# Constant matmuls on TensorE ahead of the first input and in the first attention block

## The chip, the cores and the metric

The kernel runs on one core of a Trainium2 chip. The metric is the device time of one execution in microseconds. The profiler records one more execution with all instructions; its span runs from the first instruction to the last.

## The reference

The input x is 16 images of 96 channels and 16 x 16 points. Three layers follow one another; cut to what matters here:

```python
# 1: masked convolution, then a recurrence down the 16 rows
h = conv(x, w_i2s * mask)                       # input part of all gates
for each row:                                   # lax.scan
    s = conv1d(_h, w_s2s) + h_row
    o, f, i, g = split(sigmoid(s), 4)
    c = f * c + i * g
    _h = o * tanh(c)
x = x + conv1x1(out_h, w_skip * mask) + b_skip
# 2: attention over the 256 points of an image, 6 heads of 16
t = tokens(x)
t = t + attention(layernorm(t), Wq, Wk, Wv, Wp, bp)   # causal softmax
# 3: four experts of 96 -> 384 -> 96 with gelu, the best two by a softmax gate
t = t + experts(layernorm(t), gate_w, w1, b1, w2, b2)
```

## The kernel before

Each engine has a program of its own, and semaphores order them. There are two stages.

**The recurrence.** Rows are worked in half steps `m` (a row of 8 images each, 32 in all). For a half step TensorE adds an input part (`input_part`, line 896) and a state part (`state_part`, lines 907 and 908) in one PSUM bank, and makes the skip product of an earlier half step (`skip`, line 915). ScalarE takes the sigmoid of the gates (line 500), VectorE updates the cell (lines 659 to 662), ScalarE takes its tanh (line 506), and VectorE writes the hidden state twice (lines 672 and 673) and adds a skip product to x (line 678). The state part of half step `m` needs the hidden state of `m - 2`. TensorE begins with the input parts of the first four half steps, as soon as the masked input weights (`w_dve`, line 632) and the first rows of x (`x_in[0]`) are there. VectorE masks the skip weights (line 635) when the recurrent weights have arrived, ahead of its first cell update.

**The attention and expert blocks.** The 4096 tokens are worked in 8 blocks of 512 (two images). A block has ten attention units (`UNITS`, some heads of one tile of 128 queries against 128 or 256 keys). For a unit TensorE makes the scores (`scores`, lines 999, 1001 and 1004, the last one adding the causal mask), VectorE the row maximum (`row_max`, line 735), ScalarE the exponentials with their sums (line 551), VectorE the reciprocal (line 741), GpSimd scales the probabilities (line 435), TensorE transposes them (`probs_t`, line 1015), VectorE or ScalarE copies them back (line 484), and TensorE multiplies the values (`values`, line 1036). In TensorE's program of a block, unit `j` comes with the scores of unit `j + 2` ahead of it. In all blocks but the first the expert products of the block before (`expert_out`, line 1057) are put in between. During units 1 and 4 the tokens of the next block are turned and normalised (`tokens_first`, line 959, `channels_first`, line 965).

**Between the stages.** The first block's queries and keys are projected, split into a high and a low part and laid out by DMAs (`load_queries`, line 311, `load_keys`, line 330). Meanwhile VectorE splits the expert weights (lines 646 to 653). TensorE's first scores wait for the keys. `keep_clock(count)` (line 943) multiplies constants (the identity and the mask, bf16, 128 x 384) into a bank that nobody reads then; it stands at several places between the stages and once late in the first block.

Of the kernel before, what the change touches and what calls it, by code (L numbers as in the profile page):

```python
# [22 lines left out]
BF16 = mybir.dt.bfloat16  # L23
# [41 lines left out]
def hybrid_kernel(nc, x, w_input, w_state, b_skip, wq, wk, wv, wp, bp,  # L65
                  gate_w, gate_b, w1, b1, w2, b2, ident, ident_bf, causal_bf, lower, out):
    with ExitStack() as ctx:
        def sb(name, shape, dt=F32):
            return ctx.enter_context(nc.sbuf_tensor(name, shape, dt))
# [4 lines left out]
        def sem(name):  # L74
            return ctx.enter_context(nc.semaphore(name))
# [13 lines left out]
        wskm_sb = wst_sb[:, 4 * GATE_M + C:]  # L89
        LOW, UP = slice(0, FEAT), slice(64, GATE_M)  # L90
        bsk_sb = sb("bsk_sb", [C, 1])
        wraw = sb("wraw", [C, 2 * C + 128])
        whi = sb("whi", [C, 2 * C + 128], F32R)
        wlo = sb("wlo", [C, 2 * C + 128], F32R)
# [81 lines left out]
        S = [bank("S0"), bank("S1")]  # L176
# [72 lines left out]
        kbd_in = [[sem(f"kbd_in{a}{g}") for g in range(2)] for a in range(2)]  # L249
        y_out = sem("y_out")  # L250
        kbd_in_first = sem("kbd_in_first")
        zeroed = sem("zeroed")
        w_dve = sem("w_dve")
        w_act = sem("w_act")
# [366 lines left out]
        @block.vector  # L621
        def _(dve):
            V = nc.vector
            steps = [0]

            def setup_step(ins):
# [4 lines left out]

            setup_step(V.tensor_tensor(wi_sb[:, 1], wi_sb[:, 1], wim_sb[:], ALU.mult))  # L632

# [245 lines left out]
        def _(pe):  # L879
            mm = nc.tensor.matmul  # L880
# [36 lines left out]
            def half_step(m, q, row, fresh=False, more=True):  # L917
# [3 lines left out]
                if more:  # L921
                    input_part(m + 2, (q + 2) % 4, row + 1)

            pe.wait_ge(w_dve, 1)
            pe.wait_ge(x_in[0], 16)
            for m in range(4):
# [13 lines left out]
            def keep_clock(count):  # L940

                for _ in range(count):
                    mm(F[0][:, 0:HG[0] * TT], idb_sb[:], causal_sb[:], start=True, stop=True)
# [37 lines left out]
            def scores(n, u):  # L981
                a, t, h0 = UNITS[u]
                nh, nk, s = HG[t], TT * (t + 1), 2 * a + t
                if u >= 2:
                    pe.wait_ge(exp_done, NU * n + u - 1)
                elif u == 0:
                    pe.wait_ge(qlo_done, n + 1)
                    pe.wait_ge(klo_done, n + 1)
                if u < 2:
                    queries_taken(pe, n, u)  # L990
                if t == 0:
                    keys_taken(pe, n, a, h0 // 3)
                dst = S[u % 2][:, 0:nh * nk].rearrange("p (h k) -> p h k", k=nk)
                ts = slice(s * TT, (s + 1) * TT)
                for g in range(h0 // 3, (h0 + nh - 1) // 3 + 1):
                    i0, i1 = max(h0 - 3 * g, 0), min(h0 + nh - 3 * g, 3)
                    d = dst[:, 3 * g + i0 - h0:3 * g + i1 - h0]

                    mm(d, q_st[:, g, ts], k_bd[:, a, 0, g, i0:i1, 0:nk], start=(3 * g + i0 == h0), stop=False,  # L999
                       skip_group_check=True)  # L1000
                    mm(d, q_st[:, g, ts], k_bd[:, a, 1, g, i0:i1, 0:nk], start=False, stop=False,  # L1001
                       skip_group_check=True)

                mm(dst[:, :, nk - TT:nk], idb_sb[:], causal_sb[:, 0:nh, :], start=False, stop=True, skip_group_check=True  # L1004
                   ).then_inc(scores_ready, 1)

            def probs_t(n, u, first=False):
                pe.wait_ge(scaled, NU * n + u + 1)
                if u:
                    pe.wait_ge(pt_done, NU * n + u)  # L1010
                elif not first:
                    pe.wait_ge(x2lo_done, n)
                t = UNITS[u][1]
                for i in range(HG[t] * (t + 1)):
                    last = nc.tensor.transpose(T[:, i * TT:(i + 1) * TT], p_sb[:, u % 3, i * TT:(i + 1) * TT], id_sb[:])  # L1015
                last.then_inc(pt_ready, 1)
# [27 lines left out]
            def expert_out(n, parts):  # L1044

                for s, c in parts:
                    dst = L2[s]
                    if c == 0:
                        if s == 3:
                            pe.wait_ge(comb, 16 * n + 8)  # L1050
                        else:
                            pe.wait_ge(gelu_done, NCH * n + last_chunk(dst) + 1)
                        mm(dst[:, 0:E * C], ones2[:], b2hl[:], start=True, stop=False, skip_group_check=True)
                    if s == 0:
                        pe.wait_ge(gelu_done, NCH * n + c + 1)
                    e = c // CPE
                    last = mm(dst[:, e * C:(e + 1) * C], hid[:, c, s * TT:(s + 1) * TT], w2_sb[:, c],  # L1057
                              start=False, stop=(c == NCH - 1), skip_group_check=True)
                    if c == NCH - 1:
                        last.then_inc(y_ready, 1)  # L1060
# [26 lines left out]
            def body(n, first=False, last=False):  # L1087
                tail = [divmod(i, NCH) for i in range(SPB * NCH - TAIL, SPB * NCH)]
                for j in range(NU):
                    if j:  # L1090
                        if j + 2 < NU:
                            scores(n, j + 2)
                        if not first:
                            expert_out(n - 1, out_parts(j))
                        for u in VALUES_AT.get(j, ()):
                            values(n, u, first)
                    else:
                        start = [] if first else out_parts(0)
                        expert_out(n - 1, start[:NCH])
                        scores(n, 2)  # L1100
                        expert_out(n - 1, start[NCH:])
                    probs_t(n, j, first)
                    if j == EARLY_T0 and not last:
                        pe.wait_ge(v_done, n + 1)
                        tokens_first(n + 1)
                    if j == EARLY_XT and not last:
                        pe.wait_ge(t1_done, 4 * n + 1)
                        channels_first(n + 1)
                    for s in range(SPB - 1):
                        if j == TILE_END[s] + 1:  # L1110

                            if last:
                                if s:
                                    pe.wait_ge(t1_done, 4 * n + s)
                                else:
                                    pe.wait_ge(v_done, n + 1)
                            elif s == 0:
                                pe.wait_ge(t0_done, n + 2)
                            elif s == 1:
                                pe.wait_ge(x1lo_done, n + 2)  # L1120
                            else:
                                pe.wait_ge(t1_done, 4 * n + s)
                            project_out(n, s)
                if not last:
                    pe.wait_ge(exp_done, NU * n + NU)
                    project_q(n + 1)
                for u in VALUES_AT[NU]:
                    values(n, u, first)
                if not last:
                    project_k(n + 1)  # L1130
                pe.wait_ge(t1_done, 4 * n + 3)
                project_out(n, SPB - 1)
                if not first:
                    expert_out(n - 1, tail[0:TAIL_EARLY])
                if first:
                    keep_clock(16)
                pe.wait_ge(xh2_done, 4 * n + 4)
                pe.wait_ge(pt_done, NU * n + NU)
                for s in range(SPB):
                    ins = nc.tensor.transpose(T[0:C, s * TT:(s + 1) * TT], xh2[:, s], id_sb[:])  # L1140
                ins.then_inc(x2t_ready, 1)
                if not first:
                    expert_out(n - 1, tail[TAIL_EARLY:])
                if first:
                    pe.wait_ge(w_dve, W_ALL)
                pe.wait_ge(x2hi_done, n + 1)
                expert_hidden(n, range(0, 3), first)
                pe.wait_ge(t1_done, 4 * n + 4)
                route_logits(n)
                expert_hidden(n, range(3, 9), first)  # L1150
                if not last:
                    scores(n + 1, 0)
                expert_hidden(n, range(9, NCH), first)
                if not last:
                    pe.wait_ge(route_dve, GATE_STEPS * n + 1)
                    project_v(n + 1)
                    scores(n + 1, 1)
# [13 lines left out]
            for dst, cols, ready in ((S[1], slice(C, 2 * C), k_ready), (S[0], slice(0, C), q_ready)):  # L1171
                mm(dst[0:C, :], whi[:, cols], x1lo[:], start=False, stop=True).then_inc(ready, 1)
            project_v(0)
            keep_clock(16)
            scores(0, 0)
            keep_clock(3)
            scores(0, 1)
# [79 lines left out]
```

## Time and profile before

| | |
|---|---|
| median of the runs | 439.53 us (three runs: 439.33, 439.53, 440.49) |
| profiled execution, its own time | 441.85 us |
| profiled execution, span | 439.9 us |
| mean granted TensorE clock | 0.987 |
| busy: TensorE, VectorE, ScalarE, GpSimd | 94%, 60%, 57%, 34% |

The span is shorter than the execution's own time by what lies ahead of the first and behind the last instruction. Shares of busy time are means over both stages. A granted clock of 1.00 is TensorE at 2.4 GHz, 0.50 at 1.2 GHz.

### The profile page before, as it was taken

What the parts mean: (1) busy time and instruction counts of PE and PEld (TensorE: products, weight loads), DVE (VectorE), ACT (ScalarE), POOL (GpSimd) and SP (SyncE); (2) the same over time, 40 slices, a digit from 0 to 9 for tenths busy, and PEclk for the clock granted to TensorE, in tenths of its full rate; (3) what the DMA queues carried; (4) which work ended last, traced back from release to release, by engine and by line L of the source; (5) the groups of instructions that cost most, each with busy time, mean ns of one, the idle gap of its engine ahead of it and who ended that gap; (6) DMA issues with size and microseconds to landing.
All of it is one profiled execution on the core that took longest, in us unless ns stands there. A gap on an engine that the chain in (4) does not pass through costs nothing.

```text
span 439.9 us, 10654 instructions
## 1 busy us (share of the span) xinstructions
PE 412.5 (94%) x3226; PEld 346.7 (79%) x3226; DVE 264.9 (60%) x888; ACT 252.1 (57%) x701; POOL 147.7 (34%) x313
## 2 busy tenths in 40 slices
PE   4999999788899999999999999999999999999896
PEld 4999996455578878877887788788877887788686
DVE  2799998457416861785287538744863586267415
ACT  2333333356487648765865596568656764876380
POOL 6000000625513632462156305531543254236200
PEclk9999999969999999999999999999999999999999
DMA  8600000210021012101210120022002100210000
GB/s 185 168 0 0 0 0 19 63 30 17 9 60 44 3 34 53 39 1 42 52 31 0 48 55 22 0 55 52 18 0 61 46 0 7 77 24 4 7 14 18
DMA packets 16472, 14.94 MB, mean 34 GB/s; under 512 B 7586, under 2 KB 13588, under 8 KB 16452
## 3 DMA queue, kind: packets, MB, share of 16 engines
q1 hardware_dynamic: 14788, 13.87, 12.5%
q10 hardware_dynamic: 1472, 0.68, 0.6%
q8 instruction: 10, 0.16, 0.2%
q0 software_dynamic: 192, 0.15, 0.1%
q14 instruction: 10, 0.08, 0.1%
HBM read 3.86 MB, written 1.57 MB: 12 GB/s over the span
## 4 chain that ended last, share of the span: by engine, by line
PE 62%; DVE 16%; issue 10%; POOL 5%; ACT 2%; DVEq 1%; DMA 1%; ACTq 1%; POOLq 0%; SPq 0%
PE F L1057 13%; PE T L1015 6%; PE A L1036 6%; PE F L1073 4%; PE F L1077 4%; PE F L1074 4%; PE S L999 3%; POOL p_sb L435 3%; PE S L1001 3%; DVE fc L660 2%; DVE ig L659 2%; PE S L1004 2%; DVE t_cm L678 2%; DVE xh L713 1%; DVE nmax L735 1%
## 5 line engine op out<-in xcount | busy, mean ns | idle before, releaser
L435 POOL TENSOR_SCALAR p_sb<-p_sb,rden 128x128 f32<-128x128 f32 (+1 forms) x192 | 79.7, 431 | 121.1 <-DVE rden L741 119.0
L1057 PE MATMUL F<-w_sb,hid 128*128 128x96 f32 x768 | 97.6, 272 | 0.0
L1057 PEld LDWEIGHTS F<-w_sb,hid 128*128 128x128 f32 x768 | 95.6, 192 | 0.0
L551 ACT ACTIVATE p_sb<-S,nmax 128x128 f32<-128x128 f32 (+1 forms) x192 | 78.8, 424 | 12.7 <-DVE nmax L735 12.6
L735 DVE TENSOR_REDUCE nmax<-S 128x2 f32<-128x512 f32 (+1 forms) x80 | 50.5, 632 | 56.8 <-PE S L1004 56.7
L597 ACT ACTIVATE hid<-F,b_sb 128x512 f32<-128x512 f32 x72 | 49.5, 687 | 10.5 <-PE F L1077 9.7
L1015 PE MATMUL T<-id_sb,p_sb 128*128 128x128 f32 x288 | 48.5, 287 | 7.4 <-POOL p_sb L435 6.7
L484 ACT COPY pt_sb<-T 128x512 f32<-128x512 f32 (+1 forms) x48 | 26.4, 550 | 46.0 <-PE T L1015 46.0
L1015 PEld LDWEIGHTS T<-id_sb,p_sb 128*128 128x128 f32 x288 | 31.5, 145 | 17.6 <-POOL p_sb L435 12.2
L999 PE MATMUL S<-k_bd,q_st 96*128 96x384 f32 (+2 forms) x96 | 39.4, 417 | 3.5 <-DMA k_bd<-k_cur 2.7
L551 ACT ACTIVATION_READ_ACCUMULATOR p_sb<-S,nmax 128x1 f32 x192 | 39.7, 207 | 0.0
L1036 PE MATMUL A<-pt_sb,v_cur 128*32 128x128 f32 x576 | 33.9, 281 | 0.7 <-ACT pt_sb L484 0.7
L896 PE MATMUL F<-x_pad,win_sb 96*112 (+1 forms) x192 | 27.2, 291 | 6.2 <-DMA x_pad<-in_x 6.2
L1001 PE MATMUL S<-k_bd,q_st 96*128 96x384 f32 (+2 forms) x96 | 32.7, 348 | 0.0
L810 DVE SCALAR_TENSOR_TENSOR y_sb<-F,gw,y_sb 128x96 f32<-128x96 f32 x96 | 30.5, 317 | 3.4
L506 ACT ACTIVATE tc_sb<-cell 48x128 f32<-48x128 f32 x32 | 9.8, 307 | 37.7 <-DVE cell L662 37.7
L1073 PE MATMUL F<-x2hi,w1hi 96*128 96x512 f32 x72 | 29.9, 416 | 1.4 <-ACT x2hi L592 0.8
L896 PEld LDWEIGHTS F<-x_pad,win_sb 96*112 96x112 f32 x192 | 24.9, 193 | 6.1 <-DVE win_sb L632 6.1
L1077 PE MATMUL F<-x2lo,w1hi 96*128 96x512 f32 x72 | 29.2, 406 | 0.0
L1074 PE MATMUL F<-x2hi,w1lo 96*128 96x512 f32 x72 | 28.5, 395 | 0.0
L1036 PEld LDWEIGHTS A<-pt_sb,v_cur 128*32 128x32 f32 x576 | 21.5, 110 | 8.7 <-ACT pt_sb L484 5.5
L484 DVE COPY pt_sb<-T 128x384 f32<-128x384 f32 (+1 forms) x32 | 20.0, 624 | 13.0 <-PE T L1015 13.0
(142 smaller groups left out, 789.6 us busy)
## 6 DMA issues: line engine op xcount, KB each, us to landing
k_bd<-k_cur SPq DMA_DIRECT2D x93, 32.0 KB, 2.0
q_st<-q_cur SPq DMA_DIRECT2D x28, 96.0 KB, 2.2
k_bd<-k_cur SPq DMA_DIRECT2D x93, 16.0 KB, 1.8
t_st<-t_cm SPq DMA_DIRECT2D x7, 192.0 KB, 2.4
out_y<-y_sb SPq DMA_DIRECT2D x7, 192.0 KB, 1.9
x_pad<-in_x SPq DMA_DIRECT2D x2, 612.0 KB, 7.1
w_sb<-in_w SPq DMA_DIRECT2D x1, 576.0 KB
hid<-in_w SPq DMA_DIRECT2D x1, 576.0 KB, 6.9
```

The source lines that it names most:

```text
L435: last = nc.gpsimd.tensor_scalar(p, p, rden[:, u % 3, i:i + 1], 1.0, ALU.mult, ALU.mult)
L484: copy(pt_sb[:, u % NPT, 0:w], T[:, 0:w]).then_inc(pt_done, 1)
L551: last = nc.scalar.activation(p_sb[:, u % 3, i * nk:(i + 1) * nk], S[u % 2][:, i * nk:(i + 1) * nk], ACT.Exp, bias=nmax[:, u % 3, i:i + 1] ...
L597: nc.scalar.activation(hid[:, c, :], L1[c % 4][:], ACT.Gelu, bias=b1_sb[:, c:c + 1]).then_inc(gelu_done, 1)
L735: V.tensor_reduce(nmax[:, u % 3, 0:HG[t]], S[u % 2][:, 0:HG[t] * nk].rearrange("p (h k) -> p h k", k=nk), AX.X, ALU.max, negate=True).then ...
L896: last = mm(G[q][0:GATE_M, c * HC:(c + 1) * HC], wi_sb[:, tap, c], xr[:, bs, tap:tap + W], start=(c == 0 and tap == 0), stop=ready, skip_g ...
L999: mm(d, q_st[:, g, ts], k_bd[:, a, 0, g, i0:i1, 0:nk], start=(3 * g + i0 == h0), stop=False, skip_group_check=True)
L1015: last = nc.tensor.transpose(T[:, i * TT:(i + 1) * TT], p_sb[:, u % 3, i * TT:(i + 1) * TT], id_sb[:])
L1036: last = mm(A[VW * (h % 3):VW * (h % 3) + VW, 0:TT], v, pt_sb[:, u % NPT, c0:c0 + TT], start=(kt == 0 and h < 3), stop=(kt == t and h >= 3 ...
L1057: last = mm(dst[:, e * C:(e + 1) * C], hid[:, c, s * TT:(s + 1) * TT], w2_sb[:, c], start=False, stop=(c == NCH - 1), skip_group_check=True)
L1073: mm(dst, w1hi[:, cs], x2hi[:], start=True, stop=False)
L1077: mm(dst, w1hi[:, cs], x2lo[:], start=False, stop=True).then_inc(hid_ready, 1)
```

## The change

A tile of zeros is added, which VectorE fills as its first instruction. TensorE waits for it and multiplies it 18 times with itself (bf16, 128 x 384) into bank `S[1]`, which the recurrence doesn't use, ahead of its wait for the input weights and x. `keep_clock` between the value projection and the first scores of the first block goes from 16 to 32 matmuls. In the first block alone, `keep_clock` is also called ahead of the scores of unit 2 (6 matmuls) and ahead of the transposes of units 0, 1 and 2 (4, 3 and 2). Nothing else is changed.

```diff
@@ -89,6 +89,8 @@
         bsk_sb = sb("bsk_sb", [C, 1])
+
+        idle_sb = sb("idle_sb", [128, 512], BF16)
         wraw = sb("wraw", [C, 2 * C + 128])
@@ -249,6 +251,7 @@
         kbd_in_first = sem("kbd_in_first")
+        idle_set = sem("idle_set")
         zeroed = sem("zeroed")
@@ -621,6 +624,7 @@
         def _(dve):
             V = nc.vector
+            V.memset(idle_sb[:], 0.0).then_inc(idle_set, 1)
             steps = [0]
@@ -921,6 +925,9 @@
                     input_part(m + 2, (q + 2) % 4, row + 1)
 
+            pe.wait_ge(idle_set, 1)
+            for _ in range(18):
+                mm(S[1][:, 0:384], idle_sb[:, 0:128], idle_sb[:, 128:512], start=True, stop=True)
             pe.wait_ge(w_dve, 1)
             pe.wait_ge(x_in[0], 16)
             for m in range(4):
@@ -1097,8 +1104,12 @@
                     else:
                         start = [] if first else out_parts(0)
                         expert_out(n - 1, start[:NCH])
+                        if first:
+                            keep_clock(6)
                         scores(n, 2)
                         expert_out(n - 1, start[NCH:])
+                    if first and j < 3:
+                        keep_clock((4, 3, 2)[j])
                     probs_t(n, j, first)
@@ -1171,7 +1182,7 @@
             project_v(0)
-            keep_clock(16)
+            keep_clock(32)
             scores(0, 0)
             keep_clock(3)
             scores(0, 1)
```

## Rows read from the trace of the kernel before

**Rows 1.** The page: TensorE's busy time, and its granted clock in 40 slices.
```profile
PE 412.5 (94%) x3226; PEld 346.7 (79%) x3226; DVE 264.9 (60%) x888; ACT 252.1 (57%) x701; POOL 147.7 (34%) x313
...
PEclk9999999969999999999999999999999999999999
```

**Rows 2.** The chain that ended last: start us, us, engine and line.
```profile
6.17 5.43 PE F L896 x24
...
90.16 0.61 DVE b2hl L653
```

**Rows 3.** Engines by stretch: length, busy us (count) of each, clock, DMA share, GB/s.
```profile
86.60:89.20 2.60, 0.00 (x0) 0.00 (x0) 2.60 (x3) 2.45 (x2) 1.09 (x2) 1.00 0.52 140
...
90.00:92.00 2.00, 1.73 (x7) 0.90 (x4) 1.20 (x3) 0.73 (x5) 0.00 (x0) 0.54 0.10 25
92.00:98.00 6.00, 5.41 (x20) 3.98 (x20) 2.71 (x7) 3.99 (x18) 3.09 (x8) 0.50 0.11 25
...
100.00:101.00 1.00, 1.00 (x7) 0.80 (x5) 0.55 (x6) 0.35 (x2) 0.83 (x3) 0.79 0.00 0
```

**Rows 4.** TensorE's timeline at the start: start us, us, instruction, count.
```profile
11.39 1.18 PE L896 MATMUL A<-x_pad,win_sb 96*112 96x128 f32 x8
12.41 0.38 PE L907 MATMUL F<-h_pad,wst_sb 112*112 112x128 f32 x2
...
14.38 0.38 PE L907 MATMUL A<-h_pad,wst_sb 112*112 112x128 f32 x2
```

**Rows 5.** Timeline of GpSimd's and VectorE's instructions, start and recurrence [idle before <-releaser].
```profile
0.73 0.34 POOL L400 MEMSET h_pad<- 112x288 f32 x1 [0.29 <-POOLq L1246]
...
8.38 0.26 DVE L635 TENSOR_TENSOR wst_sb<-wst_sb 112x96 f32<-112x96 f32 x1 [2.67 <-DMA bsk_sb<-in_b_skip]
8.74 0.28 DVE L659 TENSOR_TENSOR ig<-gate 48x128 f32<-48x128 f32 x1
...
12.30 0.29 DVE L673 TENSOR_TENSOR h_pad<-gate,tc_sb 48x128 f32<-48x128 f32 x1
13.90 0.28 DVE L659 TENSOR_TENSOR ig<-gate 48x128 f32<-48x128 f32 x1 [1.31 <-ACT gate L500]
...
63.45 0.28 DVE L659 TENSOR_TENSOR ig<-gate 48x128 f32<-48x128 f32 x1
...
67.42 0.28 DVE L659 TENSOR_TENSOR ig<-gate 48x128 f32<-48x128 f32 x1
```

**Rows 6.** TensorE's timeline around the wait for the first keys.
```profile
83.81 2.77 PE L943 MATMUL F<-causal_sb,idb_sb 128*128 128x384 bf16 x16
89.27 0.41 PE L999 MATMUL S<-k_bd,q_st 96*128 96x384 f32 x1 [2.69 <-DMA k_bd<-k_cur]
```

**Rows 7.** Timeline of the first block, all engines.
```profile
92.48 0.80 PE L999 MATMUL S<-k_bd,q_st 96*128 96x512 f32 x1 [0.75 <-ACT p_sb L551]
...
92.83 1.08 POOL L435 TENSOR_SCALAR p_sb<-p_sb,rden 128x128 f32<-128x128 f32 x3 [5.12 <-DVE rden L741]
...
93.97 0.69 DVE L735 TENSOR_REDUCE nmax<-S 128x2 f32<-128x512 f32 x1 [0.90 <-PE S L1004]
94.06 0.21 ACT L551 ACTIVATION_READ_ACCUMULATOR p_sb<-S,nmax 128x1 f32 x1
...
95.52 0.44 PE L1004 MATMUL S<-causal_sb,idb_sb 128*128 128x256 bf16 x1
...
98.77 0.69 DVE L735 TENSOR_REDUCE nmax<-S 128x2 f32<-128x512 f32 x1 [2.01 <-PE S L1004]
...
102.59 1.00 POOL L435 TENSOR_SCALAR p_sb<-p_sb,rden 128x256 f32<-128x256 f32 x2 [0.40 <-DVE rden L741]
...
109.24 0.48 PE L999 MATMUL S<-k_bd,q_st 96*128 96x512 f32 x1
...
109.80 0.29 PE L1004 MATMUL S<-causal_sb,idb_sb 128*128 128x256 bf16 x1
...
112.80 0.66 PE L1015 MATMUL T<-id_sb,p_sb 128*128 128x128 f32 x4 [1.37 <-POOL p_sb L435]
```

## The prediction

> **What bounds the kernel now.** I read the page first. Of a span of 439.9 us TensorE is busy 94%, and the slices give its clock as full but for one of the forty [rows 1]. That share can't decide here: the change touches two short stretches, about 6 to 14 us and 87 to 101 us, and each has a limit of its own. So I went on to the clock and engine use by stretch [rows 3], then to the chain that ended last [rows 2], then to the timelines of the engines there.
>
> The clock first. The granted clock prints 1.00 almost everywhere; it is half from 90.2 us (0.54 over 90 to 92, so nearly all of that stretch at 0.50) to 100.4 us (0.79 over 100 to 101) [rows 3]. Before that drop TensorE has nothing to run for 2.69 us: 16 constant matmuls end at 86.58 and the first scores start at 89.27 [rows 6].
> At the start the column prints 1.00 as well, but the matmuls say otherwise. The 24 input matmuls from 6.17 to 11.39 start 0.2175 us apart [rows 2, 4], while a half step of the recurrence (18 matmuls of 128 columns) takes 1.97 us, 12.41 to 14.38, 0.1094 each [rows 4]. That is the ratio of 1.2 to 2.4 GHz; I take the start to be at the lower level. The first half step begins at 12.41: 6.24 us for 32 input matmuls is 25 at the slow and 7 at the fast spacing, so the rise came near 11.6.
>
> Who sets the end in each stretch? At the start the chain runs over the input matmuls [rows 2]. After that VectorE does. From 13.90 on it works back to back; late in the loop its half steps are 1.985 us apart (3.97 for two), longer than TensorE's 1.97 [rows 4, 5]. So the recurrence ends when VectorE has done its half steps, and what counts is when VectorE starts the third one (13.90, after 1.31 us of waiting for the gates), not when TensorE does. In the second stretch the first row maximum hangs on VectorE's weight splitting, which ends near 90.7, after the scores it reads [rows 2]. Later ones wait for TensorE: VectorE idles 0.90 us before the row maximum at 93.97 and 2.01 us before the one at 98.77 [rows 7].
>
> **Part A, the start.** Added: a VectorE fill of 512 columns and 18 matmuls of 384 columns. The engines take up work at 0.73 [rows 5]. The fill is not in the trace; the nearest VectorE rows are 0.26 us for 96 columns [rows 5] and 0.69 us for 512 [rows 7], so TensorE starts between 1.0 and 1.45; I take 1.3, as 512 columns are the fill's size. VectorE's next work waits for a DMA anyway. Sixteen constant matmuls take 2.77 us at the upper level [rows 6], of which the last one's tail is about 0.33 - 0.16: 0.1625 us start to start, so 0.325 at the lower.
> If the lower level lasts as long after the first matmul as it did before (11.6 - 6.17, some 5.4 us), it ends near 6.7 to 6.8. About 17 fillers fit into that, the eighteenth ends near 7.0, and the 32 input matmuls take 3.5 us: TensorE is done at 10.5 instead of 12.41. It then waits for the first hidden state, which VectorE gives at 10.65 (two like steps end at 12.59, the second 1.94 after the first) [rows 5].
> For TensorE that is 1.8 us. But VectorE can't follow so far. Its setup instruction at 8.38 waits for the recurrent weights' DMA, which the change doesn't touch, and ends at 8.64; the first cell update moves only from 8.74 to 8.67. Then come two unchanged half steps, the second hidden state ends at 12.52, and the third half step starts at 12.55. Its gates need TensorE's start 1.49 us ahead (12.41 to 13.90), so by 11.06; 10.6 is in time. Gain: 13.90 - 12.55 = 1.35 us, from there to the end of the recurrence, since VectorE is then back to back. The 0.4 us more that TensorE gained is waiting.
>
> Bounds. Each microsecond by which the rise comes earlier or later moves the end of the input matmuls by 0.5 us (1 - 0.1094/0.2175). After the change a rise up to 1.1 us late is free. In the kernel before it isn't, and the three runs differ by 1.16 us, which would be a rise 2 us apart. That gives 0.4 to 2.1 us for A. The Trainium skill ("TensorE: Matmul & The Clock Gate", Part 1: The HAM clock gate) says that the point at which the clock rises depends on the phase at the kernel's start and differs between runs of one kernel. By that rule A would be a spread and not a number; the 1.16 us between the runs agree with it in size but don't show that the rise causes them.
>
> **Part B, the first block.** 16 more matmuls ahead of the first scores: 32 x 0.1625 = 5.2 us from 83.81, to 89.01. The next matmul could start 0.26 us before the keys land, so nothing is delayed, and the idle stretch is gone. I take it that the clock then stays up: TensorE keeps the level of 1.00 over a pause as long as the 1.37 us ahead of 112.80 [rows 7]. What the lower level cost has to be followed link by link, as most links are not TensorE's:
> - Unit 2: scores start at 92.48, when the first exponentials are done; that doesn't move, and the 6 fillers ahead (1.0 us, after scores that end near 91.0 at the upper level) fit in. Two score matmuls and the mask take 1.46 us here (to 93.94, where the row maximum's wait ends), 0.85 at the upper level (109.24 to 110.09) [rows 7]. The row maximum moves from 93.97 to 93.36, yet the exponentials wait for ScalarE, busy to 94.27 with unit 1; they move 0.4 us. The 4 fillers end about when GpSimd has scaled unit 0 (92.83 + 1.08 = 93.91): covered.
> - Unit 3: its scores end at 95.96 [rows 7], after three transposes from 93.96 on and five matmuls. In the ratio of unit 2 (0.85 to 1.46) these 2.0 us shrink to 1.3: done at 95.3, 0.7 earlier. The 3 fillers take 0.5 more; GpSimd, which gets unit 1's sums at 94.6 and takes 1.08, is done with it at 95.7: covered. The row maximum, the sums behind it and GpSimd's start on unit 2 come about 0.6 us earlier.
> - Unit 4: behind 95.7 TensorE transposes unit 1 and the next block's tokens (0.5 us each at the upper level) and multiplies the scores (0.85): 97.6 instead of 98.73, and the row maximum starts about 1.1 us earlier [rows 7]. The 2 fillers after the values stand on the path, 0.33 us, as unit 2's probabilities lie ready at 97.3.
> - Unit 4's scaling stands on GpSimd behind the norm of the next block, whose statistics follow unit 4's row maximum and unit 3's sums on VectorE; they move by 0.9. With the norm over earlier and the wait behind it gone, the scaling starts near 101.3 instead of 102.59 [rows 7]: 1.3 us.
> From there both kernels are at the upper level with the same work. I take B as 1.3 us; bounds 0.9 (the norm's gain) and 1.85 (TensorE's own, were GpSimd not to bind).
>
> **Sum.** 1.35 + 1.3 = 2.65 us. Against the profiled execution: span 439.9 to 437.25; with the 1.95 us around it 441.85 to 439.2. That execution lies 2.3 us above the runs' median, so the forecast is 439.53 - 2.65 = 436.9 us. By the bounds (A 0.4 to 2.1, B 0.9 to 1.85) this case alone spans 435.6 to 438.2.
>
> **The rivals.**
> - *The fillers at the start don't raise the clock* (they multiply zeros; no row of before shows the clock rise under constants). They would hold TensorE to 1.3 + 18 x 0.325 = 7.15 while x lies there from 6.17, and with the rise still at 11.6 the input matmuls end at 12.85, 0.45 late. With B: 438.7. For it: nothing of this kind is in the trace. Against it: 16 constant matmuls in a row run at the upper level from 83.81 on [rows 6]. Chance 0.09.
> - *The drop of the profiled execution is not in the timed runs*, so B has nothing to give. 439.53 - 1.35 = 438.2, less up to 0.3 for the last 2 fillers: 438.5. For it: the pause is in one profile only. Against: the keys' wait is in every execution. Chance 0.08.
> - *The first block falls to the lower level all the same*, through another pause, and ends on the other side. Then its 15 fillers cost 0.325 each, 4.9 us, less the 0.75 us that TensorE is idle before 92.48 [rows 7]: 4.1 late, less 1.35 for A: 442.3. It decides as soon as more than (1.35 + 0.75)/0.325, so 7 fillers, run at the lower level. Against: TensorE would be dense there. Chance 0.04.
> - *Nothing moves*, because a link that I took as free (the recurrence's first steps, the keys' DMA) sets both stretches: 439.5. Chance 0.06.
>
> The forecast itself gets 0.73. The range for 8 in 10 is 435.5 to 438.6: it leaves out the last two rivals, most of the first, and the forecast's thin tail below. About 0.3% (1.3 us, 438.2) is what a measurement tells from no change. Faster: nearly all of the forecast and some of the second rival, 0.78; within: 0.17; slower: 0.05.
>
> **What would show it.** A: the input matmuls 0.109 us apart at most positions, done near 10.5; VectorE's third half step at about 12.55 and a start of TensorE's third half step that no longer is the limit; last half steps 1.3 us earlier. B: no idle time before the first scores, a granted clock of 1.00 through 88 to 100 us, no wait of VectorE near 2 us before the row maximum of unit 4; the first block's end 2.6 us earlier. The forecast is wrong if the clock column shows 0.50 anywhere behind 10 us, if input matmuls start 0.2175 apart until 11 us, or if VectorE's third half step still waits for gates.

## The result

| | before | after |
|---|---|---|
| median of 20 runs each, taken side by side | 440.88 us (438.82 to 442.02) | 438.30 us (437.78 to 440.93) |
| profiled execution, own time | 441.85 us | 440.93 us |
| profiled execution, span | 439.9 us | 437.9 us |
| mean granted clock in the profile | 0.987 | 0.995 |

The ratio of the times is 0.9957 [0.9941, 0.9972]: faster by 1.9 us (1.2 to 2.6), or 0.43%. The medians lie 2.58 us apart. The three runs shown ahead of the prediction (median 439.53) are the first three of the twenty. Around its span the profiled execution after took 3.0 us and that of before 1.95, so spans are compared below, not own times.

The page after, TensorE's busy time and its granted clock in 40 slices. The digit of 6 of [rows 1] is gone, but one of 8 stands further on.

```profile
PE 418.3 (96%) x3275; PEld 348.6 (80%) x3275; DVE 265.5 (61%) x889; ACT 251.8 (58%) x701; POOL 147.2 (34%) x313
...
PEclk9999999999899999999999999999999999999999
```

**The start.** TensorE's timeline after (start us, us, instruction, count):

```profile
1.19 5.84 PE L930 MATMUL S<-idle_sb 128*128 128x384 bf16 x18 [1.19 <-DVE idle_sb L627]
...
6.87 2.79 PE L900 MATMUL F<-x_pad,win_sb 96*112 96x128 f32 x24
9.49 1.04 PE L900 MATMUL A<-x_pad,win_sb 96*112 96x128 f32 x8
...
10.71 0.44 PE L911 MATMUL F<-h_pad,wst_sb 112*112 112x128 f32 x2 [0.17 <-DVE h_pad L677]
```

The 18 fillers stand 0.32 us apart (6.87 - 1.19 for 18); the prediction worked out 0.325 for the lower level and 0.1625 for the upper. The 24 input matmuls behind them take 2.62 us from start to start of the next group, 0.109 each, the upper level; in [rows 2, 4] it was 0.2175. TensorE's third half step starts at 10.71 instead of 12.41 [rows 4], and the releaser is now VectorE's hidden state. VectorE's timeline after, from the fill on:

```profile
0.86 0.27 DVE L627 MEMSET idle_sb<- 128x256 uint32 x1 [0.86 <-PEq L1257]
...
8.36 0.26 DVE L639 TENSOR_TENSOR wst_sb<-wst_sb 112x96 f32<-112x96 f32 x1 [3.10 <-DMA bsk_sb<-in_b_skip]
...
12.53 0.28 DVE L663 TENSOR_TENSOR ig<-gate 48x128 f32<-48x128 f32 x1
...
72.73 0.48 DVE L645 TENSOR_TENSOR wlo<-wraw,whi 96x320 fp32r<-96x320 f32 x1
...
74.80 0.38 DVE L711 BATCH_NORM_AGGREGATE mv<-st 128x2 f32<-128x6 f32 x4
...
88.31 0.60 DVE L657 SCALAR_TENSOR_TENSOR b2hl<-b2l,id_sb,b2p 2x384 fp32r<-2x384 f32 x1
88.84 0.54 DVE L739 TENSOR_REDUCE nmax<-S 128x3 f32<-128x384 f32 x1
...
91.51 0.69 DVE L739 TENSOR_REDUCE nmax<-S 128x2 f32<-128x512 f32 x1 [0.28 <-PE S L1011]
...
95.45 0.69 DVE L739 TENSOR_REDUCE nmax<-S 128x2 f32<-128x512 f32 x1 [1.31 <-PE S L1011]
```

VectorE's third half step starts at 12.53 against 13.90 [rows 5], with no wait ahead. Of VectorE before, three rows that did not stand ahead of the prediction; the first answers to 72.73, the last to 74.80:

```profile
74.15 0.48 DVE L641 TENSOR_TENSOR wlo<-wraw,whi 96x320 fp32r<-96x320 f32 x1
75.38 0.74 DVE L704 BATCH_NORM_STATS2 st<-t 128x6 f32<-128x96 f32 x4 [0.76 <-ACT t L523]
76.65 0.38 DVE L707 BATCH_NORM_AGGREGATE mv<-st 128x2 f32<-128x6 f32 x4 [0.53 <-DVE st L704]
```

`wlo` is VectorE's first split of weights behind the recurrence. So the recurrence ends 1.42 us earlier, and at the norm behind it another 0.43 us is gained: before, VectorE idles 0.53 us between its own statistics and the aggregates that read them; after, it doesn't. The instruction `b2hl`, the last of the weight splitting, from which the first block is counted below, is 1.85 us earlier (90.16 [rows 2] against 88.31).

**The first block.** TensorE's timeline after:

```profile
81.96 5.37 PE L950 MATMUL F<-causal_sb,idb_sb 128*128 128x384 bf16 x32
87.52 0.41 PE L1006 MATMUL S<-k_bd,q_st 96*128 96x384 f32 x1 [0.20 <-DMA k_bd<-k_cur]
...
109.10 1.07 PE L1022 MATMUL T<-id_sb,p_sb 128*128 128x128 f32 x4 [1.36 <-POOL p_sb L438]
...
117.96 0.64 PE L1151 MATMUL T<-id_sb,xh 128*96 128x128 f32 x4
```

and engines by stretch after (length, busy us and count of TensorE, its loads, VectorE, ScalarE, GpSimd; granted clock; DMA share; GB/s):

```profile
86.00:88.00 2.00, 1.80 (x12) 0.94 (x10) 2.00 (x3) 1.20 (x1) 0.00 (x0) 1.00 0.26 56
98.00:100.00 2.00, 1.24 (x8) 0.67 (x6) 1.57 (x5) 1.44 (x8) 1.89 (x3) 1.00 0.00 0
109.00:110.00 1.00, 0.90 (x5) 0.90 (x6) 0.00 (x0) 0.00 (x0) 0.96 (x3) 0.60 0.00 0
110.00:111.00 1.00, 1.00 (x10) 0.80 (x12) 0.38 (x2) 0.59 (x1) 0.00 (x0) 0.50 0.06 16
112.00:113.00 1.00, 1.00 (x7) 0.68 (x6) 0.33 (x1) 0.00 (x0) 0.46 (x1) 0.69 0.00 0
```

The idle 2.69 us ahead of the first scores [rows 6] has become 0.20, and the clock is 1.00 through the stretch that ran at 0.50 [rows 3]. But from 109.2 to 112.6 it is half, right behind 1.36 us in which TensorE waits for GpSimd ahead of unit 8's transposes. Before, the same pause of 1.37 us (112.80 [rows 7]) was followed by no drop. At those transposes the kernel after is 3.70 us ahead (112.80 to 109.10); at the transposes of the second norm, where the first block's attention ends, it is 2.26 us ahead of this row of before:

```profile
120.22 0.64 PE L1140 MATMUL T<-id_sb,xh 128*96 128x128 f32 x4
```

At the end of the span 2.0 us are left.

### The profile page after: what moved, and what is told of

Same layout as the page of the kernel before. It is cut to its first block, busy times and chain, and to the rows that moved or that the text cites. A ratio compares the mean times of both kernels' runs of the same rounds, so it can differ in the third digit from the quotient of the medians.

```text
span 437.9 us, 10753 instructions
## 1 busy us (share of the span) xinstructions
PE 418.3 (96%) x3275; PEld 348.6 (80%) x3275; DVE 265.5 (61%) x889; ACT 251.8 (58%) x701; POOL 147.2 (34%) x313
## 4 chain that ended last, share of the span: by engine, by line
PE 57%; DVE 18%; issue 11%; POOL 5%; ACT 3%; DVEq 1%; DMA 1%; SPq 1%; ACTq 1%; POOLq 0%
PE F L1064 12%; PE A L1043 6%; PE T L1022 6%; PE F L1080 5%; PE F L1084 4%; PE F L1081 4%; POOL p_sb L438 3%; PE S L1006 2%; DVE fc L664 2%; ACT p_sb L554 2%; DVE ig L663 2%; PE S L1008 2%; DVE xh L717 2%; DVE t_cm L682 2%; DVE nmax L739 1%
## 5 line engine op out<-in xcount | busy, mean ns | idle before, releaser
L600 ACT ACTIVATE hid<-F,b_sb 128x512 f32<-128x512 f32 x72 | 49.5, 687 | 10.5 <-PE F L1084 9.7
L1006 PE MATMUL S<-k_bd,q_st 96*128 96x384 f32 (+2 forms) x96 | 38.1, 404 | 0.6 <-ACT p_sb L554 0.3
L1008 PE MATMUL S<-k_bd,q_st 96*128 96x384 f32 (+2 forms) x96 | 31.7, 338 | 0.0
L415 POOL TENSOR_SCALAR ve<-mv 128x4 f32<-128x4 f32 x8 | 1.9, 239 | 70.5 <-DVE mv L711 70.5
L900 PE MATMUL F<-x_pad,win_sb 96*112 (+1 forms) x192 | 24.6, 272 | 0.0
```

The source lines that it names most:

```text
L600: nc.scalar.activation(hid[:, c, :], L1[c % 4][:], ACT.Gelu, bias=b1_sb[:, c:c + 1]).then_inc(gelu_done, 1)
```

## The experiments

Up to unit 8 the rows bear the forecast's two terms out, and the time did not follow. Two things stood open. Is each term as large in a timed execution as in the profiled one? And what does the drop at unit 8 cost? My theory was that executions of one kernel differ in where and for how long the clock is low, so that a term read from one trace holds for that trace alone. Its rivals were that the second part gives little in any execution, and that the added matmuls themselves cost time.

Four figures are read from each trace. In the traces without the 18 fillers VectorE's third half step starts 1.49 us behind TensorE's (12.41 to 13.90 [rows 4, 5]), so it shows when the input matmuls are done. In those with them, e7 apart, it starts 4.17 or 4.18 us behind VectorE's mask of the skip weights (8.36 to 12.53), so it shows when the recurrent weights have arrived. `b2hl` shows when the stretch before the first block is over. The "block" is the time from `b2hl` to the transposes of the second norm, and the "rest" what is left of the span.

| trace | third half step | b2hl | lower level in the block | block | rest | span |
|---|---|---|---|---|---|---|
| before, the profile of the prediction | 13.90 | 90.16 | 90.2 to 100.4 | 30.06 | 319.7 | 439.9 |
| before, e1 | 12.84 | 89.09 | 88.4 to 91.8, 95.2 to 98.6, 112.3 to 115.7 | 31.06 | 319.7 | 439.8 |
| before, e8 | 13.48 | 89.75 | 89.6 to 99.8 | 29.92 | 319.5 | 439.2 |
| before, e9 | 13.17 | 89.36 | 88.8 to 92.2 | 28.57 | 321.1 | 439.0 |
| before, e10 | 13.80 | 89.97 | 90.4 to 97.2 | 28.92 | 319.5 | 438.4 |
| after | 12.53 | 88.31 | 109.2 to 112.6 | 29.65 | 319.9 | 437.9 |
| after, e11 | 12.51 | 88.25 | none | 28.19 | 319.9 | 436.3 |
| e2, start alone | 12.59 | 88.40 | 88.1 to 98.4, 112.0 to 115.4 | 31.30 | 319.9 | 439.6 |
| e3, block alone | 13.89 | 90.15 | none | 28.24 | 319.7 | 438.1 |
| e5, no unit fillers | 12.17 | 88.02 | none | 28.22 | 321.5 | 437.7 |
| e6, no wait fillers | 12.97 | 88.81 | 87.9 to 94.7, 111.7 to 115.2 | 31.74 | 320.0 | 440.5 |
| e4, more pauses | 12.12 | 87.95 | none | 28.24 | 319.9 | 436.1 |
| e12, more pauses | 12.32 | 88.05 | none | 28.19 | 319.9 | 436.1 |
| e7, mask later | 11.19 | 88.18 | none | 28.20 | 319.8 | 436.2 |

All in us, from one trace each; the limits of the lower level are worked out from the mean clock of stretches of 0.5 us. In each of the seven traces without the 16 added fillers in the keys' wait the level falls around the first scores; in none of the seven with them does it.

**The kernel before again** (nothing edited).

> The unchanged kernel, to see the granted clock of many executions and not of one. Theory 1 (the drop near 90 us doesn't come in every execution, or lasts differently): the mean granted clock falls into groups, one near 0.987 with spans near 439.5 us and one near 0.995 to 1.00 with spans near 437.3 us. Rival (the spread of the runs comes from the moment of the first rise, which the clock column doesn't show): 0.987 in every execution, spans between 437 and 440 us all the same. Ratio to the kernel before: 1.000 by both.

441.73 us, ratio 1.000 [0.998, 1.002]. Its executions show groups as expected: two of twelve at a mean clock of 0.995 or more (span 437.7), one at 0.992 and nine at 0.988 or less (439.4 to 440.5). The instructions are the same, but VectorE's third half step comes 1.06 us sooner, and the lower level falls into three pieces, one of them at unit 8.

**The start alone.**

```diff
-            keep_clock(32)
+            keep_clock(16)
...
-                        if first:
-                            keep_clock(6)
...
-                    if first and j < 3:
-                        keep_clock((4, 3, 2)[j])
```

> The 18 matmuls at the start alone, the first block as before. Theory (VectorE takes 1.35 us of TensorE's 1.8 us): VectorE's third half step at 12.5 us instead of 13.9, TensorE's at 10.7 instead of 12.4, the recurrence ends 1.3 to 1.4 us earlier, ratio near 0.997. Rival (TensorE's gain counts in full): the recurrence ends 1.7 us or more earlier, ratio near 0.996. The granted clock of the first block as in the kernel before: the drop near 88 to 100 us in the same share of the executions.

440.09 us, ratio 0.9967 [0.9947, 0.9986], 1.45 us (0.6 to 2.3). VectorE's timeline of this kernel:

```profile
12.59 0.28 DVE L663 TENSOR_TENSOR ig<-gate 48x128 f32<-48x128 f32 x1
...
72.82 0.48 DVE L645 TENSOR_TENSOR wlo<-wraw,whi 96x320 fp32r<-96x320 f32 x1
```

Both are where they are in the kernel after, to 0.1 us: the first part works by itself. Without the second, the first block runs low here from 88.1 to 98.4, and again at unit 8.

**The block alone.**

```diff
             V = nc.vector
-            V.memset(idle_sb[:], 0.0).then_inc(idle_set, 1)
...
-            pe.wait_ge(idle_set, 1)
-            for _ in range(18):
-                mm(S[1][:, 0:384], idle_sb[:, 0:128], idle_sb[:, 128:512], start=True, stop=True)
```

> The 16 more matmuls ahead of the first scores and the 15 in the first units alone, the start as before. Theory (the drop near 90 us goes, another one near 110 us comes in some executions): mean granted clock 1.00 in most executions, 0.995 in about a quarter, never 0.987; where the clock is 1.00 the first block ends about 1.6 us earlier than in the profiled execution of before; ratio 0.997 to 0.998. Rival (the first block's clock has nothing to do with the gain of the medians): ratio 1.000.

439.91 us, ratio 0.9969 [0.9952, 0.9986], 1.37 us (0.6 to 2.1). VectorE waits for the gates as before (the first row answers to 13.90 of [rows 5]):

```profile
13.89 0.28 DVE L662 TENSOR_TENSOR ig<-gate 48x128 f32<-48x128 f32 x1 [1.25 <-ACT gate L503]
```

TensorE then waits 0.62 us for the keys, and the block takes 28.24, with a full clock:

```profile
89.77 0.41 PE L1002 MATMUL S<-k_bd,q_st 96*128 96x384 f32 x1 [0.62 <-DMA k_bd<-k_cur]
...
118.39 0.64 PE L1147 MATMUL T<-id_sb,xh 128*96 128x128 f32 x4
```

Against the profiled execution of before, whose `b2hl` is at the same time (90.16 and 90.15), this is the second part on its own, in one trace each: 30.06 - 28.24 = 1.82 us. The medians of the two parts gain 1.45 + 1.37 = 2.8 us; both together gained 1.9 and, in e11, 2.5. The intervals allow that they add up.

**Three more traces of the kernel before** (nothing edited), for executions with another drop.

> The unchanged kernel once more, for a profile of an execution with a short drop. Theory (in the faster group the drop falls into the wait for the keys and costs next to nothing): if the mean granted clock is 0.995 or more, the clock is half for 3 to 4 us at 87 to 92 us, and the wait of VectorE ahead of unit 4's row maximum is below 1 us. If the clock is 0.987, it says nothing new.

> As the look before, whose execution was one of the slower group (0.987): theory, in an execution at 0.995 or more the clock is half for 3 to 4 us around the wait for the keys (within 86 to 92 us), where VectorE and ScalarE are the ones waited for, and the wait of VectorE ahead of unit 4's row maximum is below 1 us; rival, the short drop lies elsewhere in the span.

> The same look a third time, since which group an execution falls into can't be chosen. Theory: at 0.995 or more the short drop lies within 86 to 92 us and costs next to nothing; rival: it lies elsewhere. An execution at 0.987 says nothing new.

Own times 441.23, 440.87 and 440.2 us. Engines by stretch of the second one (e9), in the first block and near its end:

```profile
88.00:90.00 2.00, 1.20 (x4) 0.76 (x5) 1.93 (x2) 0.28 (x1) 0.00 (x0) 0.69 0.21 44
90.00:92.00 2.00, 2.00 (x8) 1.06 (x6) 0.61 (x2) 1.25 (x7) 0.00 (x0) 0.50 0.17 35
92.00:94.00 2.00, 1.47 (x8) 0.86 (x7) 1.47 (x4) 1.58 (x8) 1.08 (x3) 0.95 0.20 44
...
417.00:418.00 1.00, 1.00 (x4) 0.81 (x3) 0.00 (x0) 0.47 (x1) 0.00 (x0) 0.50 0.00 0
```

The drop in its first block is over by 92.2, after 3.4 us instead of 10.2. VectorE's timeline of e9, the row maxima of units 0 and 4:

```profile
90.16 0.56 DVE L735 TENSOR_REDUCE nmax<-S 128x3 f32<-128x384 f32 x1 [0.19 <-PE S L1004]
...
96.88 0.69 DVE L735 TENSOR_REDUCE nmax<-S 128x2 f32<-128x512 f32 x1 [1.31 <-PE S L1004]
```

Unit 4's starts 7.52 us behind `b2hl` (89.36); it was 8.61 in the profile of the prediction (98.77 to 90.16 [rows 7, 2]) and is 7.14 in the kernel after. So a short drop costs 0.33 us here (28.57 against 28.24 for the block), not 1.82. Most of that is lost at the first row maximum: it starts 0.80 us behind `b2hl`, of which VectorE waits 0.19 for the scores, against 0.53 in the kernel after (88.31 to 88.84). Behind the drop no more is lost: 0.38 us at unit 4. In the profile of the prediction the level is still low when the row maxima of units 2 to 4 wait for TensorE. e10 lies between (half until 97.2, block 28.92):

```profile
90.00:92.00 2.00, 1.85 (x8) 0.96 (x5) 1.04 (x2) 0.92 (x5) 0.00 (x0) 0.60 0.13 29
...
92.00:94.00 2.00, 1.69 (x4) 0.89 (x5) 0.84 (x3) 1.68 (x9) 1.08 (x3) 0.50 0.22 48
```

e9 loses the time that it gained in the block at another place: from 416.4 to about 419.9 the clock is half once more, and its rest is 1.4 to 1.6 us longer than that of the other four.

**No fillers in the units.**

```diff
-                        if first:
-                            keep_clock(6)
...
-                    if first and j < 3:
-                        keep_clock((4, 3, 2)[j])
```

> The changed kernel without its 15 matmuls in the first units: the start and the 32 ahead of the first scores stay. Theory (the drop near 90 us comes from the wait for the keys alone, and the pauses between the first units matter only in some executions): no drop between 86 and 91 us; mean granted clock 1.00 in about half of the executions, 0.992 to 0.996 in the others; in an execution at 1.00 the span is 435.7 to 436.5 us, so that the 15 matmuls cost 0.3 us or less. Rival (the 15 hold the clock up): a drop in nearly every execution, ratio 0.997, as the start alone.

439.72 us, ratio 0.998 [0.9959, 1.0002], an interval that reaches no change. In the profile the block takes 28.22, as it does with the 15 fillers (28.19 in e11): where the clock is full they cost nothing that shows. But only 1 of 12 executions has a mean granted clock of 0.998 or more, where half were expected; of the kernel after 25 of 32 have, and of e7, run on the same chip with these fillers in, 7 of 8. So these fillers change how often the clock falls. In which pause they do it isn't shown: the one trace has no drop in the first block and one in the last, as e9 has too; engines by stretch:

```profile
410.00:420.00 10.00, 9.97 (x46) 8.00 (x46) 2.38 (x8) 6.25 (x9) 0.50 (x1) 0.83 0.06 21
```

**No added fillers in the keys' wait**, so that the drop comes and the unit fillers run at the lower level.

```diff
-            keep_clock(32)
+            keep_clock(16)
```

> The changed kernel with 16 instead of 32 matmuls ahead of the first scores, its 15 matmuls in the first units kept: the third rival of the prediction put to the test on purpose, as the drop now comes from the wait for the keys and the fillers meet it. Theory (they run at the lower level and stand on the path): clock 0.984 to 0.992, matmuls of 384 columns 0.32 us apart in the first units, first block 2 to 4 us longer than at the upper level, median above 441 us. Rival (other engines' waits cover them): as with the start alone, 440.1 us, or less, since the level rises sooner.

439.69 us, ratio 0.9978 [0.9954, 1.0002], where over 441 was expected. TensorE's timeline:

```profile
88.11 0.66 PE L1006 MATMUL S<-k_bd,q_st 96*128 96x384 f32 x1 [2.89 <-DMA k_bd<-k_cur]
...
91.18 2.13 PE L950 MATMUL F<-causal_sb,idb_sb 128*128 128x384 bf16 x6
...
92.85 0.88 PE L1006 MATMUL S<-k_bd,q_st 96*128 96x512 f32 x1
```

The six fillers start at 91.18, and unit 2's scores behind them at 92.85. The row maximum of unit 4 starts 9.22 us behind `b2hl`, 0.63 more than in the start-alone kernel (8.59), which has no unit fillers and a drop at the same wait. But the level rises at 94.7 instead of 98.4, so part of it comes back: the block is 31.74 against 31.30, 0.44 us. Five of its ten executions took over 440.2 us and two of those over 442, but the median stayed below. The third rival's 4.1 us for the block supposed that all 15 fillers run at the lower level; here the level rises after some of them. Whether the fillers bring the rise forward isn't shown, as it came at 92.2 and 97.2 in e9 and e10 without them.

**More pauses filled**: unit 8's and two smaller ones.

```diff
-                    if first and j < 3:
-                        keep_clock((4, 3, 2)[j])
+                    if first and j < 9:
+                        keep_clock((4, 3, 2, 0, 5, 3, 0, 0, 7)[j])
```

> The changed kernel with constant matmuls also in the pauses ahead of the transposes of units 4, 5 and 8 (5, 3 and 7). Theory (the pause of 1.36 us ahead of unit 8 lets the clock drop in a quarter of the executions, 1.4 us each): mean granted clock 1.00 in every execution, spans 435.9 to 436.7 us, the upper group near 437.8 gone, mean 0.3 to 0.4 us below the changed kernel, ratio 0.994 to 0.995. Rival (the fillers stand in the way of work that is ready, or the drop comes from another pause): clock 0.995 in a quarter of the executions as before, or spans above 436.7 us at a clock of 1.00.

438.31 us, ratio 0.9929 [0.9904, 0.9955]; span of the profile 436.1, clock 1.0. The kernel after and this one were then run on one chip:

> The changed kernel on the same chip as the one with more fillers. Theory: three quarters of the executions at a granted clock of 0.998 to 1.00 with spans near 436 us, a quarter at 0.995 or 0.996 with spans 1.2 to 1.6 us longer; ratio 0.994 to 0.996.

> The kernel with fillers in the later pauses on the same chip as the changed one. Theory: no execution below 0.998, spans as those of the changed kernel at the same clock (the 15 more matmuls stand where TensorE waits), mean 0.3 to 0.4 us below the changed kernel. Rival: a longer span at the same clock, as the fillers delay work that is ready.

After 438.18 us, 0.9944 [0.9922, 0.9966]; with more pauses filled 438.01, 0.9941 [0.9921, 0.9961]. The intervals cover each other: no difference that can be measured. Nor does the clock tell them apart for certain: 17 of 18 executions with more pauses filled have 0.998 or more and 25 of 32 of the kernel after, but in these two runs it is 11 of 12 and 10 of 12. TensorE's timeline with more pauses filled (e12):

```profile
107.31 1.30 PE L950 MATMUL F<-causal_sb,idb_sb 128*128 128x384 bf16 x7
108.83 0.66 PE L1022 MATMUL T<-id_sb,p_sb 128*128 128x128 f32 x4 [0.23 <-POOL p_sb L438]
```

The pause ahead of unit 8 is down from 1.36 to 0.23 us, and the block takes 28.19, as in e11, where the pause stood and no drop followed. So the fillers are free at the upper level, and the pause alone costs nothing; the drop behind it does, 29.65 - 28.19 = 1.46 us.

**What is late next at the start**: the mask of the skip weights moved behind the first cell update (in the kernel with more pauses filled).

```diff
-            dve.wait_ge(w_rec_in, 16 * N_WREC)
-            setup_step(V.tensor_tensor(wsk_sb[:], wsk_sb[:], wskm_sb[:], ALU.mult))
...
+                if m == 0:
+                    dve.wait_ge(w_rec_in, 16 * N_WREC)
+                    setup_step(V.tensor_tensor(wsk_sb[:], wsk_sb[:], wskm_sb[:], ALU.mult))
```

> The changed kernel with the fillers in the later pauses, and VectorE's masking of the skip weights, which waits for the recurrent weights' DMA, moved from ahead of the first cell update to behind it, where VectorE waits for ScalarE. TensorE's own work is untouched. Theory (VectorE sets the end of the recurrence): the first cell update at 8.4 us instead of 8.65, the third half step at 12.2 to 12.3 instead of 12.53, the recurrence and the span 0.25 to 0.3 us earlier. Rival (TensorE sets it): the end of the recurrence unchanged within 0.05 us.

437.75 us, ratio 0.9938 [0.9915, 0.996]. VectorE's timeline:

```profile
7.31 0.28 DVE L661 TENSOR_TENSOR ig<-gate 48x128 f32<-48x128 f32 x1 [2.17 <-POOL nhalf L407]
...
11.19 0.28 DVE L661 TENSOR_TENSOR ig<-gate 48x128 f32<-48x128 f32 x1
...
72.61 0.48 DVE L643 TENSOR_TENSOR wlo<-wraw,whi 96x320 fp32r<-96x320 f32 x1
```

Neither the theory nor its rival held: the third half step comes 0.93 us sooner than in e4 (12.12), and the recurrence ends no sooner (72.61, e4 72.36). TensorE's timeline and VectorE's say why:

```profile
14.73 0.47 PE L912 MATMUL F<-h_pad,wst_sb 112*112 112x128 f32 x2 [1.21 <-DMA x_pad<-in_x]
...
16.31 0.28 DVE L661 TENSOR_TENSOR ig<-gate 48x128 f32<-48x128 f32 x1 [1.19 <-ACT gate L503]
```

TensorE waits 1.21 us for x's later rows, and VectorE 1.19 us ahead of its fifth half step. So in this execution the next bound behind VectorE's start is that DMA, under 1 us away; whether the kernel is faster for it the intervals don't tell.

## Why the prediction was wrong in the number and right in most of its links

The forecast was 436.9 us, 2.63 below the median shown; measured were 438.3, inside the range, 1.23 below that median and 2.58 below the median of the twenty runs that stand beside it.

**Part A held.** In the profiled execution: fillers from 1.19 (forecast 1.3), rise by 6.87 (6.7 to 6.8), input matmuls done at 10.53 (10.5), VectorE's third half step at 12.53 (12.55). VectorE is the bound there and not TensorE, of whose 1.70 us 1.37 reach VectorE. Only the fill was mis-sized, without effect: it took 0.27 us, and its row shows 256 elements of 32 bits.

The third half step stands at 13.90, 12.84, 13.48, 13.17 and 13.80 in five traces of the kernel before. The Trainium skill ("TensorE: Matmul & The Clock Gate", Part 1: The HAM clock gate) says that the point of the rise differs between runs of one kernel. These five bear it out: the 32 input matmuls take 5.55 us in e1 (5.80 to 11.35) and 6.54 in e10 (5.77 to 12.31), which by the prediction's spacings puts the rise at an estimated 9.9 and 11.9. The mean of the five is 13.44. In the seven traces whose start is that of the kernel after it stands at 12.12 to 12.97, mean 12.46, and moves with the arrival of the recurrent weights, not with the rise. So the mean gain is 0.98 us, and with the 0.43 us at the first norm, which no step of mine had, 1.41. The start alone measured 1.45.

**Part B: the links held, one size was off.** By the profiled execution and `b2hl`, the row maximum of unit 2 came 0.61 us sooner (93.97 - 90.16 against 91.51 - 88.31; forecast 0.61), and that of unit 4 1.47 (98.77 - 90.16 against 95.45 - 88.31; forecast 1.1). There the mis-sizing begins. GpSimd's scaling of unit 4 came 1.58 us sooner (102.59 - 90.16 against 99.16 - 88.31; forecast 1.3), and another 0.3 came behind it by e11 (1.87 for the block), where I had put nothing. The term is 1.82 to 1.87 us, at its upper bound of 1.85 and not at 1.3. As a mean over the five traces of before it is 29.71 - 28.24 = 1.47, and the block alone measured 1.37.

**A step that failed: "I take it that the clock then stays up".** I took it from one trace that kept its level over the pause of 1.37 us ahead of unit 8. Eleven traces have that pause unfilled, and in four of them (e1, e2, e6, after) a drop follows it. The drop costs the profiled execution after 1.46 us, and 7 of 32 executions of the kernel after have a mean clock of 0.995 or 0.996.

**The step that failed and set the number: "That execution lies 2.3 us above the runs' median, so the forecast is 439.53 - 2.65 = 436.9 us."** The terms were read from a trace with a late rise and a drop of 10 us, and taken off the median of runs that by their own times were not such executions. By mean granted clock, 89 executions of the kernel before fall into three groups, and the kernel after into two:

| mean granted clock | before: executions, span | after: executions, span |
|---|---|---|
| 0.998 or more | none | 25, median 436.3 (435.9 to 436.7) |
| 0.995, 0.996 | 19, median 437.6 (436.6 to 438.1) | 7, median 437.8 (437.2 to 438.2) |
| 0.992 | 14, median 439.1 (438.5 to 439.5) | none |
| 0.988 or less | 56, median 439.8 (439.0 to 441.8) | none |

The first group of before has own times of 438.5 to 440.0 us, the others of 440.35 and more. By that, two of the three runs shown (439.33, 439.53) belong to the first, which holds 19 of 89, and 8 of the twenty; their clock itself was not recorded. That the median of three fell into it was bad luck; to subtract 2.65 from it was the error. Nor is the 1.16 us between the three runs a matter of the rise alone, as the bounds of A had it: the third run (440.49) is of another group. From a span of 437.6 to a clear one of 436.3 there are 1.3 us to gain, and not 2.65. The profiled execution belonged to the third group. Against it the sum forecasts 439.2; a clear execution after is 439.9 - 436.3 = 3.6 us shorter (e11: 1.91 up to `b2hl`, 1.87 in the block, less 0.18 in the rest). Against the median of twenty, 440.88 - 2.65 = 438.2, where 438.3 was measured; by the ratios the sum lies just outside one interval (1.2 to 2.6 us) and inside that of e11 (1.5 to 3.4). That the sum comes so near is partly luck: over these traces A gave about 1.0 us and not 1.35, the norm 0.43 that was not forecast, B about 1.5 and not 1.3, and the rest took 0.27 back. I had written down the 2.3 us and not asked whether they were what the change removes.

The second rival asked half of it: "the drop of the profiled execution is not in the timed runs", 438.5 us, chance 0.08. It was put as all or nothing. All 89 executions have a mean clock under 0.998, and the five traces show drops of 3.4 to 10.2 us that begin around the keys' wait. The price depends on where a drop lies and not on its length alone: 3.4 us cost 0.33 in e9 and 1.46 at unit 8, 6.8 us cost 0.68 in e10, and 10.2 us 1.7 to 1.8 in e8 and the profile of the prediction. The first rival fell (the level was up behind 18 matmuls of zeros); so did the fourth. The third's drop did not come in the units with the fillers, and in e6, where some of them did run at the lower level, the price was 0.44 us.

**What stays open.** No trace shows an execution of before whose only drop is the short one, so that the first group's drop is argued and not shown. Put together from parts (e1's `b2hl` 89.09, e9's block 28.57, a rest of 319.6) it would have a span of 437.3, within its group. Why the clock falls behind unit 8's pause in one execution and not in the next was not tried, nor was the drop in the last block (e5, e9). From the end of the recurrence (`wlo`) to `b2hl` it is 15.6 us in each of the eight traces with the added fill and 16.0 in the six without it, the 0.43 us at the first norm. The same eight have the 18 matmuls, so it isn't shown which of the two does it. Some of it is given back: the rest is about 0.27 us longer where the fill is there (319.9 against 319.6 as means, without e5 and e9). Why was not tried.

## What to carry to other kernels

Before terms read from a profile are taken off a median, ask which of the timed executions the profile is like: a distance between the profiled time and the median, of the size of the effect, may be the effect. What a clock drop costs is to be followed link by link, not taken from its length: 3.4 us at half the clock cost 0.33 us around the first scores and 1.46 at unit 8. Where a pause is once seen without a drop, that is one execution; more traces of the unchanged kernel show how far it differs.

## What was not expected of the hardware

- Multiplying zeros raised the clock: with 18 matmuls of zeros from 1.19 on, the input matmuls are 0.109 us apart from 6.87 on; without them they were 0.2175 apart from 6.17 to 11.39.
- The granted clock prints 1.00 in the first microseconds, where the spacing of the input matmuls of before (0.2175 against 0.109 us) is that of the lower level.
- The same pause of 1.36 or 1.37 us was followed by half the clock in some executions and not in others, and near 416 us (e5, e9) the clock fell with no pause of over 0.67 us in the 10 us ahead of it.
